# Attention with split scores: the moves of queries and keys go from SyncE's queue to ScalarE's

### What does this kernel compute?

```python
x = L0_attn_x                                  # (1, 2048, 128), 16 heads of 64
xn = _layernorm(x, axis=-1)
# attention
q, k, v = to_heads(xn @ w_qkv.T)
fenc = fourier @ w_fproj.T + b_fproj
q = q * cos + rotate_half(q) * sin + fenc
k = k * cos + rotate_half(k) * sin + fenc
attn = softmax(einsum('bhid,bhjd->bhij', q, k) * scale)
s = einsum('bhij,bhjd->bhid', attn, v) ... @ w_out.T + b_out
# 64 routed experts (top 8) and 2 shared ones
g = _silu(_L0_ffn_ref(xn, ...))
return x + s * g
```

### Which lines change?

The moves leave SyncE's queue. ScalarE's queue issues them behind its exponentials: at step 9 of a head the keys of chunks 0 and 1 and then their queries (4 transfers), at step 13 the keys of chunk 2 (2), at step 15 the keys of chunk 3 (2) and then all the rest (4): the queries of chunks 2 and 3, `qm2` and `km2`. That is 12 transfers a head, where SyncE issued 18 from step 10 on, in three parts of 6; the largest of them are longer now. The counts of the semaphores and the waits on them follow. For the first head ScalarE issues the 12 at once, where SyncE issued 6.

```diff
--- before.py
+++ after.py
@@ -45,9 +45,10 @@
 VW = 2 * DH + 2
 OW = DH + 1
 DMA = 16
-MOVES_MAX = 4
-MOVES_REST = 6
+MOVES_MAX = (4, 2, 2)
+MOVES_REST = 4
 MAX_AT = 1
+KEYS_AT = (9, 13, 15)
 
 PROJ_AT = (0, 3, 7, 9)
 ADD_AT = (3, 6, 10, 12)
@@ -322,16 +323,6 @@
             sp.wait_ge(cw_turned, 4)
             sp.dma_start(w_in[:], w_head[0]).then_inc(w_loaded, DMA)
 
-            def move(part, first, end, a, chunks):
-
-                sp.wait_ge(lo_done, chunks + end)
-                c = slice(first * 512, end * 512)
-                for dst, src, p0 in ((qm1[a][0:DH, c], qk_hi, 0), (qm1[a][DH:P, c], qk_lo, 0),
-                                     (km1[a][0:DH, c], qk_hi, DH), (km1[a][DH:P, c], qk_hi, DH)):
-                    sp.dma_start(dst, src[p0:p0 + DH, c]).then_inc(moved_max[part], DMA)
-                for dst, src, p0 in ((qm2[a][0:DH, c], qk_hi, 0), (km2[a][0:DH, c], qk_lo, DH)):
-                    sp.dma_start(dst, src[p0:p0 + DH, c]).then_inc(moved_rest, DMA)
-
             def swap(c, consumed):
 
                 sp.wait_ge(aux_free, on_dve(consumed))
@@ -349,7 +340,6 @@
 
             def unit(U, g, k, last):
                 qc, hd = U % NQ, U // NQ
-                a = hd % 2
                 if U == 1:
                     sp.wait_ge(aux_ready, k)
                     sp.dma_start(wo_sb[:], w_out[g]).then_inc(wo_loaded, DMA)
@@ -360,9 +350,6 @@
                             max_row(it[1], k)
                         elif it[0] == "proj":
                             swap(it[1], k)
-                    if qc == 1 and s == MAX_AT + 1 and not (last and a == 1):
-                        for part, (first, end) in enumerate(((0, 2), (2, 3), (3, 4))):
-                            move(part, first, end, 1 - a, 4 * (hd + 1) + 8 * g)
                 if qc == 1 and not last:
                     sp.wait_ge(w_split, hd + 2 + 2 * g)
                     sp.dma_start(w_in[:], w_head[g * 2 + (hd + 2)]).then_inc(w_loaded, DMA)
@@ -371,13 +358,6 @@
 
             for c in range(4):
                 swap(c, c + 1)
-            sp.wait_ge(gate_done, 4)
-            sp.wait_ge(lo_done, 4)
-            for dst, src, p0 in ((qm1[0][0:DH, :], qk_hi, 0), (qm1[0][DH:P, :], qk_lo, 0),
-                                 (km1[0][0:DH, :], qk_hi, DH), (km1[0][DH:P, :], qk_hi, DH)):
-                sp.dma_start(dst, src[p0:p0 + DH, :]).then_inc(moved_max[0], DMA)
-            for dst, src, p0 in ((qm2[0][0:DH, :], qk_hi, 0), (km2[0][0:DH, :], qk_lo, DH)):
-                sp.dma_start(dst, src[p0:p0 + DH, :]).then_inc(moved_rest, DMA)
             sp.wait_ge(w_split, 1)
             sp.dma_start(w_in[:], w_head[1]).then_inc(w_loaded, DMA)
             k = 0
@@ -422,9 +402,9 @@
                     _, U, qt, kc = it
                     a, qc = (U // NQ) % 2, U % NQ
                     if qc == 0 and qt == 0 and kc == 0:
-                        pe.wait_ge(moved_max[0], DMA * MOVES_MAX * (U // NQ + 1 + 2 * g))
-                    if qc == 0 and qt == 0 and kc >= 2 and U // NQ + 2 * g > 0:
-                        pe.wait_ge(moved_max[kc - 1], DMA * MOVES_MAX * (U // NQ + 2 * g))
+                        pe.wait_ge(moved_max[0], DMA * MOVES_MAX[0] * (U // NQ + 1 + 2 * g))
+                    if qc == 0 and qt == 0 and kc >= 2:
+                        pe.wait_ge(moved_max[kc - 1], DMA * MOVES_MAX[kc - 1] * (U // NQ + 1 + 2 * g))
                     q0 = qc * QC + qt * P
                     last = mm(dst, qm1[a][:, q0:q0 + P], km1[a][:, kc * 512:(kc + 1) * 512], start=True, stop=True)
                 elif kind == "turn_max":
@@ -581,7 +561,7 @@
                 a, qc = (U // NQ) % 2, U % NQ
                 if L % STEPS == 0 and i == 1:
                     if qc == 0:
-                        pe.wait_ge(moved_rest, DMA * (2 + MOVES_REST * (U // NQ)) + 2 * DMA * MOVES_REST * g)
+                        pe.wait_ge(moved_rest, DMA * MOVES_REST * (U // NQ + 1 + 2 * g))
                     pe.wait_ge(max_rows, DMA * (U + 1) + DMA * UNITS * g)
                 if L >= 2 and i == 1:
                     pe.wait_ge(exp_pool, pool_tiles(L - 1) + PAIR_POOL * g)
@@ -687,11 +667,9 @@
 
                 if c == 0 and not first:
 
-                    act.wait_ge(moved_max[0], DMA * MOVES_MAX * hn)
-                    if hn > 1:
-                        act.wait_ge(moved_max[1], DMA * MOVES_MAX * (hn - 1))
-                        act.wait_ge(moved_max[2], DMA * MOVES_MAX * (hn - 1))
-                    act.wait_ge(moved_rest, DMA * (2 + MOVES_REST * (hn - 1)))
+                    for part in range(3):
+                        act.wait_ge(moved_max[part], DMA * MOVES_MAX[part] * hn)
+                    act.wait_ge(moved_rest, DMA * MOVES_REST * hn)
                 act.wait_ge(rope_sum, 4 * hn + c + 1)
                 nc.scalar.activation(qk_hi[:, c * 512:(c + 1) * 512], turn1[:, c % 2, :], ACT.Copy).then_inc(hi_done, 1)
 
@@ -779,6 +757,24 @@
                 act.wait_ge(aux_ready, k + 1)
                 nc.scalar.activation(ot_sb[:], aux_bank(k), ACT.Copy).then_inc(ot_copied, 1)
 
+            def move_keys(part, a, chunks):
+
+                first, end = ((0, 2), (2, 3), (3, 4))[part]
+                act.wait_ge(lo_done, chunks + end)
+                c = slice(first * 512, end * 512)
+                for dst, src, p0 in ((km1[a][0:DH, c], qk_hi, DH), (km1[a][DH:P, c], qk_hi, DH)):
+                    act.dma_start(dst, src[p0:p0 + DH, c]).then_inc(moved_max[part], DMA)
+                if part == 0:
+                    for dst, src, p0 in ((qm1[a][0:DH, c], qk_hi, 0), (qm1[a][DH:P, c], qk_lo, 0)):
+                        act.dma_start(dst, src[p0:p0 + DH, c]).then_inc(moved_max[part], DMA)
+
+            def move_rest(a):
+
+                c = slice(1024, N)
+                for dst, src in ((qm1[a][0:DH, c], qk_hi[0:DH, c]), (qm1[a][DH:P, c], qk_lo[0:DH, c]),
+                                 (qm2[a][0:DH, :], qk_hi[0:DH, :]), (km2[a][0:DH, :], qk_lo[DH:P, :])):
+                    act.dma_start(dst, src).then_inc(moved_rest, DMA)
+
             def unit(U, g, k, last):
                 for s in range(STEPS):
                     L = U * STEPS + s
@@ -795,10 +791,17 @@
                     sl = STEPS * (U % NQ) + s
                     if sl - 1 in ADD_AT and not (last and U // NQ == 1):
                         high_part(ADD_AT.index(sl - 1), U // NQ + 1 + 2 * g, False)
+                    if sl in KEYS_AT and not (last and U // NQ == 1):
+                        move_keys(KEYS_AT.index(sl), 1 - U // NQ % 2, 4 * (U // NQ + 1) + 8 * g)
+                        if sl == KEYS_AT[-1]:
+                            move_rest(1 - U // NQ % 2)
                     if sl == SPLIT_AT and not last:
                         high_weights(U // NQ + 2 + 2 * g)
                 return k
 
+            for part in range(3):
+                move_keys(part, 0, 0)
+            move_rest(0)
             high_weights(1)
             for L in range(LEAD):
                 exp_step(L, 0)
```

### Where does the old version spend its time?

How to read it: one execution, slowest core, us unless ns; L and a number is a source line. 1 busy time by engine, 2 the same in 40 slices (tenths; PEclk the granted TensorE clock), 3 DMA queues, 4 the chain that set the end, 5 groups by cost and what they waited for, 6 DMA issues and landing times.

```text
span 1424.6 us, 42091 instructions
## 1 busy us (share of the span) xinstructions
PE 1353.7 (95%) x17456; PEld 890.4 (63%) x17456; DVE 1228.2 (86%) x2199; ACT 1165.8 (82%) x1846; POOL 1149.8 (81%) x1185
## 2 busy tenths in 40 slices
PE   7879968999999999999999999999999999999997
PEld 5658843566666666666666666666666666666665
DVE  6857879989898989898989899988999898989883
ACT  4723414999999998999899989989999889999996
POOL 2657763989798978988898889888989798979866
PEclk7989977999999999999999999999999999999998
DMA  7000020303020302121121212020302030302101
GB/s 252 3 0 1 12 62 13 73 10 71 9 65 12 68 12 57 26 54 27 35 48 32 49 24 59 22 59 17 66 17 64 13 70 10 71 10 65 37 2 32
DMA packets 45519, 57.94 MB, mean 41 GB/s; under 512 B 10576, under 2 KB 29680, under 8 KB 44528
## 3 DMA queue, kind: packets, MB, share of 16 engines
q1 hardware_dynamic: 45328, 55.25, 16.4%
HBM read 12.09 MB, written 1.05 MB: 9 GB/s over the span
## 4 chain that ended last, share of the span: by engine, by line
PE 57%; ACT 12%; DVE 11%; POOL 9%; issue 5%; SPq 3%; DMA 3%; POOLq 0%; ACTq 0%; DVEq 0%
PE ps_s L593 10%; PE ps_s L594 9%; PE ps_a L429 9%; PE ps_o L620 5%; PE ps_o L619 5%; PE ps_o L617 5%; ACT ph L752 5%; POOL pl L1151 4%; DVE max_p L917 3%; ACT pf L760 3%; ACT ps_s L763 3%; PE ps_a L452 2%; POOL turn L1131 2%; SPq L331 2%; POOL swapped L1129 2%
## 5 line engine op out<-in xcount | busy, mean ns | idle before, releaser
L1151 POOL TENSOR_TENSOR pl<-pf,ph 128x512 f16<-128x512 f32 x640 | 731.1, 1159 | 140.8 <-ACT pf L760 137.0
L917 DVE TENSOR_REDUCE max_p<-ps_a 128x1 f32<-128x512 f32 x1024 | 688.1, 683 | 97.4 <-PE ps_a L429 85.0
L752 ACT ACTIVATE ph<-ps_s 128x1024 f16<-128x1024 f32 x512 | 530.2, 1035 | 99.9 <-PE ps_s L594 95.4
L619 PE MATMUL ps_o<-v,ph 128*128 128x64 f16 x4096 | 447.3, 193 | 0.0
L617 PE MATMUL ps_o<-v,ph 128*128 128x65 f16 x4096 | 446.7, 192 | 0.2 <-ACT o_raw L775 0.2
L620 PE MATMUL ps_o<-v,pl 128*128 128x65 f16 x4096 | 445.9, 192 | 0.0
L617 PEld LDWEIGHTS ps_o<-v,ph 128*128 128x128 f16 x4096 | 379.9, 96 | 63.9 <-ACT o_raw L775 0.6
L619 PEld LDWEIGHTS ps_o<-v,ph 128*128 128x128 f16 x4096 | 375.8, 96 | 68.9
L429 PE MATMUL ps_a<-km,qm 128*128 128x512 f16 x1024 | 392.8, 385 | 11.4 <-DMA km<-qk_hi 11.3
L593 PE MATMUL ps_s<-qm,km 128*128 128x512 f16 x1024 | 388.0, 379 | 11.6 <-DVE pl L1017 9.9
L594 PE MATMUL ps_s<-qm,km 66*128 66x512 f16 x1024 | 389.7, 381 | 0.0
(11 more groups left out here) (155 smaller groups left out, 1467.0 us busy)
## 6 DMA issues: line engine op xcount, KB each, us to landing
swapped<-turn SPq DMA_DIRECT2D x256, 64.0 KB, 2.1
qm<-qk_hi SPq DMA_DIRECT2D x30, 128.0 KB, 2.4
km<-qk_hi SPq DMA_DIRECT2D x30, 128.0 KB, 2.4
qm<-qk_hi SPq DMA_DIRECT2D x60, 64.0 KB, 2.0
km<-qk_hi SPq DMA_DIRECT2D x60, 64.0 KB, 2.0
w_sb<-w SPq DMA_DIRECT2D x2, 1280.0 KB, 7.2
qm<-qk_lo SPq DMA_DIRECT2D x15, 128.0 KB, 2.4
km<-qk_lo SPq DMA_DIRECT2D x15, 128.0 KB, 2.4
```

The source lines that it names most:

```text
L619: mm(dst[:, 0:DH], ph[:, L % 4, c], v_sb[a][:, kt, VW - DH:VW], start=False, stop=False, skip_group_check=True)
L752: nc.scalar.activation(ph[:, L % 4, :].rearrange("p (i q) -> p i q", i=2), ps_s[:, L % 2, :, :], ACT.Exp, scale=SCALE)\
L917: V.tensor_reduce(max_p[:, U % 2, qt, kc:kc + 1], src, AX.X, ALU.max).then_inc(aux_free, 1)
L1151: G.tensor_tensor(pl[:, L % 4, c], pf[:, n % PF, :], ph[:, L % 4, c], ALU.subtract).then_inc(pl_pool, 1)
```

### How fast was the old version?

| | before |
|---|---|
| time, median of 3 runs | 1429.05 us (1428.43 to 1429.59) |
| the profiled execution | 1426.43 us, span 1424.6 us |
| TensorE (PE) busy | 1353.7 us, 95% |
| VectorE (DVE) busy | 1228.2 us, 86% |
| ScalarE (ACT) busy | 1165.8 us, 82% |
| GpSimd (POOL) busy | 1149.8 us, 81% |
| shares of the chain that ended last | PE 57%, ACT 12%, DVE 11%, POOL 9%, issue 5%, SPq 3%, DMA 3% |

### What happened to the run time?

The kernel now needs 4.3% more time.

The kernel takes 1489.99 us after the change (1489.12 to 1491.09, four runs) against 1428.74 us before (1427.74 to 1429.59, four runs): a ratio of 1.043, 95% interval 1.0416 to 1.0445, that is 61 us slower. The profiled execution has a span of 1487.0 us, where it was 1424.6 us.

A forecast was written before the change was run, and what follows sets the result against it. TensorE and ScalarE were taken as both close to full in attention. Per head, 7.7 us of issues, 6.2 after hiding, less 3 idle and 0.7 for keys, left 2.5: 38 us over fifteen heads, 1468 us, range 1436 to 1508.

The forecast's parts named there:

- the forecast loss of 38 us: Whole kernel: 2.5 us lost a head, 38 us over fifteen heads, for a predicted time of 1468 us.
- One issue needs 0.64 us on ScalarE's queue too: ScalarE's queue: twelve issues a head at 0.64 us each, 7.7 us a head in which no exponential starts.
- Each burst hides about 0.5 us behind the exponential in front of it: ScalarE's three bursts a head: each hides 0.5 us or so, leaving 6.2 us of 7.7 us a head.
- ScalarE's idle time near the bursts takes up 3 us a head: ScalarE in each head: idle time of 1.5 us in the bursts' stretch and as much around it absorbs 3 us.
- Earlier keys give back 0.7 us a head: TensorE in each head: keys sent earlier shorten its wait for moved keys, a gain of 0.7 us.
- The first head costs 1 to 2 us: Before the first head: moves issued while ScalarE has little to do cost an estimated 1 to 2 us.
- The way to the other side: ScalarE's queue: issues of 0.1 us or less, or beside exponentials, give about 1420 us; faster by over 0.2% had chance 0.12.

### Why was the prediction right, and which terms were mis-sized?

The prediction said 1468 us, slower, with a range of 1436 to 1508 us; measured are 1489.99 us. The direction and the mechanism held. The sizes of several terms did not, and the forecast loss of 38 us stands against 61. That the sum came as near as this is in part luck, as one term was too high where the others were too low.

**The main cause.** DMA issues on ScalarE's in-order queue stop its exponentials, and the burst of six at step 15 is where most of that reaches TensorE. With the change's own twelve issues a head left on ScalarE and only the last four put off from step 15 to step 18, the kernel took 1438.52 us, 9.9 us over the kernel before, in place of 61. With the twelve issued one at a time behind exponentials it took 1428.19 us against 1427.01. With the same transfers in the same order issued by SyncE behind its row maxima it took 1427.56 us against 1428.67. So it is neither the transfers, nor their order, nor the number of issues on ScalarE's queue, but that six of them stand in a row at step 15. How much of this is the length of the row and how much its place is not separated: no run has six in a row at another step. The place does matter. Behind two issues at step 13 (0.81 us of gap) TensorE waited 0.61 us for exponentials; behind four at step 9 (1.59 us of gap) it stood for 0.20 us.

**One issue needs 0.64 us on ScalarE's queue too.** This was an estimate from SyncE's queue and was right for most: 0.62 us, with the next 0.65 us later. The Trainium skill, in "DMA: Bandwidth & Descriptors", section "Issuing engines are not separate DMA queues", says that issuing from several engines saves only sequencer time, "usually small relative to the DMA itself". The trace agrees as to the latency: by kind of transfer, the median is 2.0 to 3.8 us from issue to landing. But on the queue of a nearly full engine it is this sequencer time that stopped the exponentials.

**Each burst hides about 0.5 us behind the exponential in front of it, and of 7.7 us of issues a head 6.2 us are left.** Slightly too much: the gaps right behind bursts sum to 81.7 us over fifteen heads, 5.4 us a head. Where no issue was long, the burst of four hid 0.8 us (2.42 us from its first start to its last end, against a gap of 1.59 us) and that of six 1.1 us (3.71 against 2.60 us), since the first issue begins under the last exponential but one.

**ScalarE's idle time near the bursts takes up 3 us a head of them.** Somewhat too much. Of the loss of 61 us, 15.4 us are the clock's (below) and at most 2.6 us were given back by the earlier keys, so an estimated 46 to 48 us of the 81.7 us of gaps reached the end, and 2.2 to 2.4 us a head were taken up. Slack is not one pool that bursts draw from, either. With only the keys' and the first queries' issues on ScalarE, gaps of 35.7 us cost 12.8 us; with the six split, gaps of 48.6 us cost 9.9 us. Of TensorE's 41.7 us of waits for exponentials after the change, 34.5 us lie behind the bursts of six, 7.2 us behind those of two, and none behind those of four; with the six split there are 6.3 us.

**The clock was left out.** This is the largest term that was missing, and the prediction put it at nothing without a reason. When TensorE had stood for 2.0 to 3.2 us behind the burst of six, the granted clock fell in eight of fifteen heads to the lower of its two levels (1.2 GHz), mostly for some 3 us: a score matmul took 0.61 to 0.63 us in place of 0.38. This comes to 15.4 us by the granted clock, 1.0 us a head. With the keys' issues alone on ScalarE no such dip was left. The Trainium skill, in "TensorE: Matmul & The Clock Gate", Part 1, describes a gate that passes half of the pulses when the array has been little used, and the trace agrees, with matmuls starting 0.43 us apart in place of 0.22. Together the two fit the sum: between the profiled executions TensorE is idle for 39.2 us more and its busy time is 23.2 us longer, 62.4 us of span. The 7.8 us of the 23.2 above the 15.4 are there without any dip too: with the keys' issues alone on ScalarE TensorE's busy time is 8.6 us longer than before, with the six split 9.8 us. A likely reason, not tested: a matmul is recorded with 0.38 us though the next can start 0.22 us later, so a short pause counts as busy.

**Earlier keys give back 0.7 us a head.** Too much. The wait did go, from 11.3 us to 0.9, but with the same transfers on SyncE, where it fell to 0.5 us, the kernel was faster by 0.08% (0.18% faster to 0.01% slower), at most 2.6 us. There TensorE waited 9.6 us for GpSimd's part of the row maxima instead (1.4 us before), and its idle time stayed at 71 us: behind the keys stood another engine.

**The first head costs 1 to 2 us.** It cost nothing: twelve issues from 206.10 us on hold the queue until 215 us, but the first exponential starts at 230.57 us, against 231.04 us before.

**The sum over again.** Over the 38 us: 11 us less for gaps that were smaller, 10 us more for idle time that took up less, 8 to 10 us more for the keys and 15 us more for the clock, which makes some 61 us.

**The way to the other side**, issues of 0.1 us or issues that run beside the exponentials, would have given 1420 us. The 0.62 us of one issue refute the first half. The second is true of single issues, though not of a burst, and even then the kernel only came to 1428 us, since there was no gain to be had.

That ScalarE waits in order for GpSimd's low parts is no part of the 61 us that could be measured: with and without these waits, the issues being on SyncE, the ratios were 1.0203 and 1.0195, each with an interval wider than the difference. Both of those kernels had a wait of another origin (TensorE's for row maxima, told below), so a cost of a few us can't be excluded.

### What carries over to other kernels?

Count a DMA issue as some 0.65 us of the queue that it is in, which was so on SyncE's and on ScalarE's, and look at how many stand in a row and where, not at their sum. One behind an exponential was nearly free here. Four in a row left a gap of 1.6 us at one step and of 0.5 us at another, and TensorE hardly noticed either; six in a row left 2.6 us and more, which the two score buffers did not cover, and took the TensorE clock along. Before moving issues off a queue, check that the wait they are to shorten is on the path and what stands behind it; here 11.3 us of it were worth at most 2.6. And on any queue look at what stands behind the moved issues.

### What did the runs show that had not been expected?

- SyncE's queue, which looks idle, is sensitive in one place. With four moves put ahead of the small transfer of the row maxima (step 9 in place of 10) TensorE waited 28.9 us in all for it and the kernel took 1453.05 us; one step later it took 1427.56 us.
- ScalarE's queue is ahead of its engine by more than the running instruction: an issue at 730.71 us began 0.18 us into one exponential, and the next exponential, which stands ahead of it in program order, began only at 731.00 us.
- A single issue on ScalarE's queue was mostly recorded with 0.47 us, the later ones of a burst with 0.61 to 0.63 us.
- Some issues are much longer: 1.94 us for the last of four at 732.09 us in the kernel with the rest at step 18, and 3.81 us for four at 208.60 us after the change. After the change, such an issue in a burst of six is what makes gaps of 3.2 to 4.0 us out of 2.6. The kernel before has such issues too, on SyncE's queue (1.85 us at 646.80 us). The runs do not tell what held them.
- TensorE's clock fell in the same way behind pauses that no issue on ScalarE's queue had made, where SyncE's queue held back the row maxima (four heads). The kernel before has no such fall between 240 and 1416 us.
